# Two heads per PSUM bank in the values of the mixer, with 64-column weights and a new order of scores and values

**Trace summary.** The page is one execution under the profiler, slowest core; times in us unless marked ns, Lnnn a source line. Parts: engine busy times, 40 slices in busy tenths (PEclk is TensorE's granted clock), DMA queues, the critical chain, the costliest instruction groups (busy, mean ns, idle before and its releaser), DMA issues. The chain is left out here.

```text
span 2062.0 us, 33808 instructions
## 1 busy us (share of the span) xinstructions
PE 1905.9 (92%) x11718; PEld 1682.1 (82%) x11718; DVE 1521.6 (74%) x2468; ACT 1083.5 (53%) x1881; POOL 1228.2 (60%) x1730
## 2 busy tenths in 40 slices
PE   3773999999999999999999999999896599999997
PEld 3772888888888888888888888888795488888886
DVE  5995778778778778778778778777456387777775
ACT  3664556566566656656556556565433243333332
POOL 2553666666666666666666666665444176666664
PEclk9886999999999999999999999999997799999998
DMA  3335334333334233333343443440656411111210
GB/s 105 122 133 159 94 73 95 87 75 85 85 78 81 86 81 74 89 85 74 88 85 73 90 85 71 71 85 14 166 158 234 126 38 60 58 59 57 60 38 21
DMA packets 138565, 180.34 MB, mean 87 GB/s; under 512 B 43665, under 2 KB 83889, under 8 KB 138417
## 3 DMA queue, kind: packets, MB, share of 16 engines
q1 hardware_dynamic: 138416, 178.44, 35.0%
HBM read 135.64 MB, written 42.76 MB: 87 GB/s over the span
## 5 line engine op out<-in xcount | busy, mean ns | idle before, releaser
L604 POOL TENSOR_SCALAR mix_dec<-mix_cum,c_cumT 128x256 f32<-128x256 f32 (+1 forms) x1024 | 417.3, 428 | 397.3 <-DVE mix_ps_c L770 388.9
L644 PE MATMUL mix_ps_c<-mix_bc 128*128 128x128 f32 (+1 forms) x3072 | 547.9, 271 | 1.5 <-DVE mix_m_l L779 1.1
L762 DVE TENSOR_TENSOR mix_bc<-mix_ps_p,mix_bc 128x512 fp32r<-128x512 f32 x512 | 346.8, 687 | 191.3 <-ACT mix_bc L725 124.0
L644 PEld LDWEIGHTS mix_ps_c<-mix_bc 128*128 128x128 f32 x3072 | 459.6, 190 | 19.0 <-issue 3.2
L732 ACT ACTIVATE mix_m_h<-mix_ps_c 128x384 fp32r<-128x384 f32 x512 | 249.5, 492 | 412.2 <-DVE mix_ps_c L770 411.9
L73 PE MATMUL mix_ps_p<-m_xh,mix_w_h 128*128 128x512 f32 x1024 | 400.7, 391 | 14.6 <-DVE mix_w_l L739 10.7
L74 PE MATMUL mix_ps_p<-m_xl,mix_w_h 128*128 128x512 f32 x1024 | 400.8, 391 | 0.0
L75 PE MATMUL mix_ps_p<-m_xh,mix_w_l 128*128 128x512 f32 x1024 | 400.4, 391 | 0.0
L610 POOL TENSOR_TENSOR mix_dec<-mix_dec,mix_mask 128x512 f32<-128x512 f32 x256 | 332.2, 1298 | 21.3
L770 DVE TENSOR_TENSOR mix_ps_c<-mix_ps_c,mix_dec 128x384 f32<-128x384 f32 x512 | 283.9, 560 | 66.6 <-PE mix_ps_c L644 66.0
L779 DVE TENSOR_TENSOR mix_m_l<-mix_ps_c,mix_m_h 128x384 fp32r<-128x384 f32 x512 | 274.1, 549 | 22.4 <-ACT mix_m_h L732 4.7
(11 more groups left out here) (239 smaller groups left out, 3251.4 us busy)
## 6 DMA issues: line engine op xcount, KB each, us to landing
mix_cum<-cum_scratch SPq DMA_DIRECT2D x64, 1024.0 KB, 9.2
vT_scratch<-e_vs SPq DMA_DIRECT2D x16, 512.0 KB, 3.0
val_scratch<-e_vtok SPq DMA_DIRECT2D x16, 512.0 KB, 2.7
mix_w_raw<-w_bc SPq DMA_DIRECT2D x32, 256.0 KB, 4.4
mix_vst<-val_scratch SPq DMA_DIRECT2D x128, 64.0 KB, 6.9
mix_vT<-vT_scratch SPq DMA_DIRECT2D x64, 128.0 KB, 2.9
y_scratch<-mix_yst SPq DMA_DIRECT2D x64, 128.0 KB, 2.5
out_yb<-y_scratch SPq DMA_DIRECT2D x64, 128.0 KB, 2.9
```

The lines of the kernel that those rows point to most:

```text
L604: last = pool.tensor_scalar(dec[t % 3][:, s, c * SEQ:c * SEQ + w], cum[i % 3][:, j, s * SEQ + c * P:(s + 1) * SEQ], ncumT[:, tile, g * GH ...
L644: return pe.matmul(ps_c[:, s, c * SEQ:c * SEQ + SEQ - c * P], bc[t % 2][:, keys, 0, own], bc[t % 2][:, queries, 1, seen], start=c == 1 and ...
L762: v.tensor_tensor(bc[t % 2][:, 1, b, :], ps_p[(2 * t + b) % PB][:], f32(bc[t % 2][:, 0, b, :]), ALU.subtract).then_inc(bl_done, 1)
```

**Timings so far.**

| what | us |
|---|---|
| median of 3 runs | 2057.09 |
| the profiled execution, time / span | 2063.75 / 2062.0 |
| PE (TensorE matmul), busy | 1905.9 (92%) |
| PEld (TensorE weight load), busy | 1682.1 (82%) |
| DVE (VectorE), busy | 1521.6 (74%) |
| ACT (ScalarE), busy | 1083.5 (53%) |
| POOL (GpSimd), busy | 1228.2 (60%) |
| matmuls of the values (L657 and L654), busy, 2048 of them | 283.7 + 259.1 |
| matmuls of the scores (L644), busy, 3072 of them | 547.9 |

**Task.**

```python
M = CB * jnp.exp(diff)                      # CB = C_c B_c^T per head, diff = cum_l - cum_m where m <= l
Y = M @ val_ch + jnp.einsum('blhn,bhdn,blh->bhld', C_c, h, jnp.exp(cum)) + Dh * val_ch
h_new = jnp.exp(last)[:, :, None, None] * h + jnp.einsum('blhd,blhn,blh->bhdn', val_c, B_c, jnp.exp(last[:, None, :] - cum))
```

**Patch.** The weights of the values become 64 columns wide for the high part of the scores (two heads, high and low values, 16 columns each) and 32 for the low part, where they were 128 and 64. Two heads share a bank; there are two banks, used in turn, four staging tiles and four store semaphores. VectorE evacuates each bank by itself: 128 pairs of operations on 32 partitions in place of 64 pairs on 64 partitions. In `scores_and_values` the first score of each sequence goes ahead of the first value matmul, and the third score of chunk 1 moves ahead of the values of chunk 1.

```diff
-        vp = [sc.sb(f"vp{k}", [P, TPB, GH, 2, GCH], F32R) for k in range(2)]
+        VSTEP = 2 * PCH + HD
+        vp = [sc.sb(f"vp{k}", [P, TPB, GH * VSTEP], F32R) for k in range(2)]
...
-        yst = [sc.sb(f"yst{k}", [GCH, BLK]) for k in range(2)]
+        yst = [sc.sb(f"yst{k}", [PCH, BLK]) for k in range(4)]
...
-        ps_y = sc.bank("ps_y")
+        ps_y = [sc.bank(f"ps_y{k}") for k in range(2)]
...
+            def window(j):
+                return j * VSTEP - j % PH * HD
+
             def value(t, s, c, low):
                 i, g, q, j = place(t)
-                o = i % 2
+                bank = ps_y[t // PH % 2]
+                at = window(j)
...
+                keys = vp[i % 2][:, s * CPS + c, at:at + (PCH if low else 2 * PCH)]
                 if low:
...
+                    return pe.matmul(bank[0:PCH, seen], keys, m_l[t % 2][:, s, mine], start=False,
+                                     stop=(j % PH == PH - 1 and s == 1 and c == CPS - 1), skip_group_check=True)
+                return pe.matmul(bank[0:2 * PCH, seen], keys, m_h[t % 2][:, s, mine],
+                                 start=(j % PH == 0 and s == 0 and c == 0), stop=False, skip_group_check=True)
...
+                if t % GH == 0:
+                    pe.wait_ge(vp_done, t // GH + 1)
+                if t % PH == 0:
+                    at_least(pe, y_evac, h - 1)
...
                 for s in range(2):
-                    if o is not None:
-                        value(o, s, 0, False)
                     if s == 0:
                         pe.wait_ge(bl_done, 2 * t + 2)
                     at_least(pe, ml_done, 2 * (t - 1) + s + 1)
                     score(t, s, 1, 0)
                     if o is not None:
+                        value(o, s, 0, False)
+                    score(t, s, 1, 1)
+                    if o is not None:
                         value(o, s, 0, True)
-                    score(t, s, 1, 1)
+                    score(t, s, 1, 2)
                     if o is not None:
                         value(o, s, 1, False)
                         done = value(o, s, 1, True)
                         if s == 1:
                             done.then_inc(pv_done, 1)
                     score(t, s, 0, 0)
-                    score(t, s, 1, 2)
                     score(t, s, 0, 1)
                     score(t, s, 0, 2).then_inc(c_done, 1)
...
-                    if t % GH == 2 and t >= GH + 2:
-
-                        evacuate(t // GH - 1)
-                        evacuate_high(t // GH - 1)
+                    if t % PH == 0 and t >= 4:
+
+                        evacuate(t // PH - 2)
+                        evacuate_high(t // PH - 2)
```

More of the change, by code:

```diff
@@ L30 @@
 GCH = GH * HD
+PH = 2
+PCH = PH * HD
 CPS = SEQ // P
@@ L497, in stage_mixer @@
         vst = [sc.sb(f"vst{k}", [P, TPB, GCH]) for k in range(2)]
-        vp = [sc.sb(f"vp{k}", [P, TPB, GH, 2, GCH], F32R) for k in range(2)]
-        d_param = sc.sb("d_param", [GCH, GROUPS])
-        vT = [sc.sb(f"vT{k}", [GCH, BLK]) for k in range(2)]
-        yst = [sc.sb(f"yst{k}", [GCH, BLK]) for k in range(2)]
+        VSTEP = 2 * PCH + HD
+        vp = [sc.sb(f"vp{k}", [P, TPB, GH * VSTEP], F32R) for k in range(2)]
+        d_param = sc.sb("d_param", [PCH, GH // PH, GROUPS])
+        vT = [sc.sb(f"vT{k}", [PCH, GH // PH, BLK]) for k in range(2)]
+        yst = [sc.sb(f"yst{k}", [PCH, BLK]) for k in range(4)]
         LW = SEQ + P
@@ L518, in stage_mixer @@
         vT_in = [sc.sem(f"vT_in{k}") for k in range(2)]
-        y_out = [sc.sem(f"y_out{k}") for k in range(2)]
+        y_out = [sc.sem(f"y_out{k}") for k in range(4)]
         w_hi, w_lo = sc.sem("w_hi"), sc.sem("w_lo")
@@ L527, in stage_mixer @@
         UNITS = GH * ITERS
+        HALVES = UNITS // PH
         block = ctx.enter_context(nc.Block())
@@ L553, in load_vT @@
                 g, q, k = i // NBLK, i % NBLK, i % 2
-                at_least(sp, yl_done, i - 1)
+                at_least(sp, yl_done, 2 * (i - 1))
                 sp.dma_start(vT[k][:], d["vT"][g * GCH:(g + 1) * GCH, q * BLK:(q + 1) * BLK]
-                             ).then_inc(vT_in[k], 16)
+                             .rearrange("(a c) l -> c a l", c=PCH)).then_inc(vT_in[k], 16)
             def store(i):
[L559 to L563, removed]
+                first = i // NBLK * SEQS + 2 * (i % NBLK)
+                for a in range(GH // PH):
+                    h = 2 * i + a
+                    sp.wait_ge(y_evac, h + 1)
+                    sp.dma_start(d["y"][first:first + 2, a * PCH:(a + 1) * PCH, :].rearrange("s c l -> c s l"),
+                                 yst[h % 4][:].rearrange("c (s l) -> c s l", s=2)).then_inc(y_out[h % 4], 16)
             load_weights(0)
             sp.dma_start(mask[:], d["mask"]).then_inc(small_in, 16)
-            sp.dma_start(d_param[:], d["d_param"]).then_inc(small_in, 16)
+            sp.dma_start(d_param[:], d["d_param"].rearrange("(a c) g -> c a g", c=PCH)).then_inc(small_in, 16)
             for i in range(ITERS + 3):
@@ L578, in _ @@
                     store(i - 3)
-            for k in range(2):
-                sp.wait_ge(y_out[k], 16 * (ITERS // 2))
+            for k in range(4):
+                sp.wait_ge(y_out[k], 16 * (HALVES // 4))
         @block.gpsimd
@@ L590, in diag @@
             def diag(k, part):
-                return bass.AP(vp[k], part * GCH, [[TPB * GH * P, P], [GH * P, TPB], [P + HD, GH], [1, HD]])
+                row = GH * VSTEP
+                return bass.AP(vp[k], part * PCH, [[TPB * row, P], [row, TPB], [VSTEP, GH], [1, HD]])
             for t in range(UNITS):
@@ L646, in score, with bank_free @@
                                  stop=c == 0 and m == 2, skip_group_check=True)
+            def window(j):
+                return j * VSTEP - j % PH * HD
             def value(t, s, c, low):
                 i, g, q, j = place(t)
-                o = i % 2
+                bank = ps_y[t // PH % 2]
+                at = window(j)
                 seen = slice(s * SEQ + c * P, (s + 1) * SEQ)
                 mine = slice(c * SEQ, c * SEQ + SEQ - c * P)
+                keys = vp[i % 2][:, s * CPS + c, at:at + (PCH if low else 2 * PCH)]
                 if low:
[L654 to L659, removed]
+                    return pe.matmul(bank[0:PCH, seen], keys, m_l[t % 2][:, s, mine], start=False,
+                                     stop=(j % PH == PH - 1 and s == 1 and c == CPS - 1), skip_group_check=True)
+                return pe.matmul(bank[0:2 * PCH, seen], keys, m_h[t % 2][:, s, mine],
+                                 start=(j % PH == 0 and s == 0 and c == 0), stop=False, skip_group_check=True)
+            def bank_free(t):
+                h = t // PH
+                if t % GH == 0:
+                    pe.wait_ge(vp_done, t // GH + 1)
+                if t % PH == 0:
+                    at_least(pe, y_evac, h - 1)
             def scores_and_values(t, o):
[L663 to L667, removed]
+                if o is not None:
+                    bank_free(o)
                 for s in range(2):
-                    if o is not None:
-                        value(o, s, 0, False)
                     if s == 0:
@@ L689, in values @@
                 i, g, q, j = place(t)
+                bank_free(t)
                 pe.wait_ge(ml_done, 2 * (t + 1))
@@ L739, in split_weights, with evacuate, evacuate_high @@
                 v.tensor_tensor(w_l[j][:], w_raw[j][:], f32(w_h[j][:]), ALU.subtract).then_inc(w_lo, 1)
[L741 to L752, removed]
+            def evacuate(h):
+                i, a = h // 2, h % 2
+                v.wait_ge(pv_done, PH * (h + 1))
+                v.wait_ge(vT_in[i % 2], 16 * (i // 2 + 1))
+                at_least(v, y_out[h % 4], 16 * (h // 4))
+                v.scalar_tensor_tensor(yst[h % 4][:], vT[i % 2][:, a, :], d_param[:, a, i // NBLK:i // NBLK + 1],
+                                       ps_y[h % 2][PCH:2 * PCH, :], ALU.mult, ALU.add).then_inc(yl_done, 1)
+            def evacuate_high(h):
+                v.wait_ge(yl_done, h + 1)
+                v.tensor_tensor(yst[h % 4][:], ps_y[h % 2][0:PCH, :], yst[h % 4][:], ALU.add).then_inc(y_evac, 1)
             v.wait_ge(small_in, 32)
@@ L780, in _ @@
                                         ALU.subtract).then_inc(ml_done, 1)
-            evacuate(ITERS - 1)
-            evacuate_high(ITERS - 1)
+            evacuate(HALVES - 1)
+            evacuate_high(HALVES - 1)
             weights.split_lo(v)
```

**Outcome.** Faster: a run takes 1.2% less time than it did.

The changed kernel takes 2031.72 us (median of 4 runs, 2030.77 to 2035.06), the kernel before beside it 2057.3 us. The ratio is 0.9878 with a 95% interval of 0.9861 to 0.9896: 25 us faster. The profiled execution took 2031.21 us, its span is 2029.4 us. The profiled execution of the kernel before has a span of 2062.0 us, 32.6 us more, but 7.0 us of these lie outside the mixer: from its first projection to its last value matmul the kernel before takes 1254.0 us (193.8 to 1447.8) and the changed one 1228.4 us (190.8 to 1419.2), 25.6 us less.

The account below looks back on a forecast made before the run. TensorE was taken to bound the mixer through the distance between matmuls. From 2057 us, 59 came off for shorter steps, 13 were added for evacuation waits and 4 for low-weight units: 2015 us, between 2002 and 2034.

Parts of the forecast that it names:

- What bounds the mixer: Mixer, 400 to 700 us: TensorE sets the pace, busy 299.88 of 300 us, so the distance between matmuls counts.
- What is saved: Scores and values: six long and four short steps per sequence instead of eight and two, saving 0.23 us per unit, 58 to 59 us.
- What the order has in it: Scores and values: 64-column weights and the moved third score of chunk 1 together give 0.91 us per sequence instead of 1.03.
- What the evacuation costs: First score waits for m_l behind VectorE's evacuation: 128 units at about 0.14 us, 18 us instead of 5; low weights add 4.
- the delay isn't carried on: VectorE in the mixer: about 8.3 us of work in 9.2 over two units, so a wait does not pass on.
- What stood on the other side: Value weight loads: narrower ones give no shorter step, only VectorE's doubled evacuation is left, 2074 us; chance of slower 0.05.

**Why the prediction was right in direction, and short by 17 us of 42.**

The forecast was 2015 us, within 2002 to 2034; measured were 2031.72. The narrow value weights are the main cause of the gain: with weights of 128 and 64 columns put back into the changed kernel it took 2081.6 us, 50 us more. What took back about 21 us is the wait for `m_l`, the low part of the multiplied scores, behind the evacuation in VectorE's queue: there are twice as many evacuations, and a score now stands where a value matmul used to fill part of the wait. With each evacuation moved behind `m_l` the kernel took 2010.3 us. The forecast named both; it had the first too large and the second too small, and since both errors lie on the same side, the sum missed by 17 us. Its steps, one by one; a plain unit is one in which VectorE evacuates no bank.

**What bounds the mixer: right.** The forecast said that TensorE sets the pace, so that only the distance from one matmul to the next counts. The changed kernel executes 2017 matmuls in 300 us in place of 1979 at a granted clock of 1.00 in both, and the additional work of VectorE cost nothing by itself: with the evacuation moved behind the m_l subtractions, and not one instruction less, the kernel took 2010.3 us.

**What is saved: mechanism right, size too large.** The forecast took each distance as the longer of the columns moved and the next weight load, and the new arrangement as two long steps fewer in each sequence, 0.23 us per unit and 59 us in all. The mechanism is shown by the wide weights put back: the plain unit then took 4.855 us, its scores and values 2.096 in place of 1.885. But from the kernel before to the changed one the plain unit shrank by 0.181 us and not by 0.23, from 4.826 to 4.645 us: 46 us. The 20 matmuls of scores and values saved 0.206 us: a short step takes 0.060 us and not the assumed 0.057, and a long one, on average, 0.117 us now and 0.116 before, not 0.114 in both. The 12 projections of the unit became 0.024 us slower, which the forecast had left at their old pace. This term is 13 us of the 17.

**What the order has in it: not split off in the forecast.** It gave one saving for the width and the order together. The new order on the kernel before took 2070.0 us, 12 us more than the kernel before beside it; the old order in the changed kernel 2040.0 us, 8 us more than the changed one. So the order pays only together with the width, as a step that is the longer of columns moved and next load implies.

**What the evacuation costs: mechanism right, size too small.** The forecast said that the first score of the next unit waits for m_l behind the evacuation, 128 times in place of 64, at 0.14 us each and some 0.3 us more in the 14 units where the low weights are made too, 17 us more in all. Measured were 0.18 us and 0.59 us, 29 us of waiting against 8 before: 21 us more, 4 more than forecast. Most of the waiting comes from the place of the evacuation: moved behind m_l, it left about 7 us of waiting, and the kernel was 21 us faster. Of the 21 us more, the doubling alone makes about 6: with the old order put back in the changed kernel the waits come to 14 us. The other 15 come from the first score's place ahead of the value matmul. That the delay isn't carried on was right: the plain units between two evacuations take 4.645 us, as long as with the evacuation moved (4.646).

**What stood on the other side fell.** The way to a slower kernel was that narrower loads give no shorter step; the unit shows that they do. That way, at 2074 us, comes near the kernel with the wide weights put back, 2081.6 us; the 7 us between them are about what the new order costs in plain units (256 x 0.03 us), which it left out.

The sum as measured: -46 for the shorter units, +21 for the waits, -25 us; forecast were -59 and +17. Read the other way round, from the kernel before (2057.6 us beside these runs): the new order with wide weights costs 12 us, the second bank and the doubled evacuation 12 us more, and the narrow weights then take off 50.

**What to carry to other kernels.**

Where TensorE alternates short matmuls, list for each step the columns moved and the width of the next weights. In this kernel the longer of the two set the step. Narrow weights paid behind 128-column matmuls (the next distance was 0.06 us in place of 0.11, or 0.12 in place of 0.17); behind a 256-column score the 256-column value matmul was followed after 0.12 us with 128 weight columns already. The order decided which load stood behind which. Before an operation is made more frequent on an engine that isn't the bottleneck, look for what stands behind it in that engine's queue: here 1.4 us of work, harmless in itself, stood ahead of the one result that the bottleneck engine waits for, and the waits took back nearly half of the gain. A matmul in front that doesn't need this result hides part of the wait: without it the waits grew by 15 us here.

**What the runs showed that was not expected.**

With the new order a plain unit costs about 0.03 us more than the count of steps says: in the kernel before, order alone took it from 4.826 to 4.857 us. Part of it lies in the projections that follow, whose order and operands are untouched: their 12 matmuls take 2.735 us before, about 2.75 with the new order alone or the narrow weights alone, and 2.759 with both, because more of them start 0.231 to 0.236 us apart in place of 0.227. It isn't the evacuation, since plain units of the kernel with the evacuation moved show 2.760 too. The cause stays open; in the changed kernel it is 6 us.

The Trainium skill, "TensorE: Matmul & The Clock Gate", section "Back-to-back issue gap", gives about 81 ns per matmul as the sustained distance at 128 columns. In the changed kernel four matmuls in a row start 0.06 us apart (805.87, 805.93, 805.99, 806.05; the first three move 128 columns), so the measurement decides; in the kernel before, where the value weights had 128 columns, a 128-column value matmul was followed after 0.11 us.

The page of the profile can name another reason for a wait than the true one. Its group of the scores' weight loads (busy, mean ns, then the idle time just before them and what ended it), first of the changed kernel, then of the one with the evacuation moved:

```profile
L652 PEld LDWEIGHTS mix_ps_c<-mix_bc 128*128 128x128 f32 x3072 | 475.6, 189 | 54.5 <-issue 44.1
```

```profile
L652 PEld LDWEIGHTS mix_ps_c<-mix_bc 128*128 128x128 f32 x3072 | 477.4, 189 | 16.9 <-issue 7.1
```

It says "issue" (no wait that the profile shows) for 44.1 of 54.5 us, yet making m_l ready earlier, by the same operations in another order, took 37 us of issue away. So most of it hung on the wait for m_l. It isn't the price of that wait, since the kernel became only 21 us faster.
